# Row norms' roots and reciprocals as a power of -0.5 on GpSimd, with the layer norms' shift and the end of the keys' rotation

### Which function is being tuned?

```python
def _layernorm(x, axis=-1, eps=1e-5):
    m = jnp.mean(x, axis=axis, keepdims=True)
    v = jnp.var(x, axis=axis, keepdims=True)
    return (x - m) / jnp.sqrt(v + eps)

def rmsnorm(x, g):                                   # EPS = 1e-06
    var = jnp.mean(x * x, axis=-1, keepdims=True)
    return x * jax.lax.rsqrt(var + EPS) * g

# x: (4, 2048, 2048), w_dq: 2048x768, w_dkv: 2048x512, w_kr: 2048x64
q = rmsnorm(x @ w_dq, g_q) @ w_uq
kv = rmsnorm(x @ w_dkv, g_kv)
k_pe = apply_rope((x @ w_kr)[:, :, None, :], cos, sin)
...
x = x + attention(_layernorm(x))
x = x + feed_forward(_layernorm(x))
```

### What does the change do?

The root on ScalarE, the reciprocal on VectorE and (for the layer norms) the shift on VectorE become instructions on GpSimd: an addition of epsilon, a power of -0.5, and the shift. The means of squares come out of the Square itself through its scale. The last two steps of the keys' rotation, a difference and a sum of 128x32, move to GpSimd too; the issues of the query weights' DMAs take their place between them, and `project_rest` waits for VectorE's two products alone. Two functions leave: ScalarE's `deviation` and VectorE's `shift`.

```diff
@@ gpsimd_program
-    for i in range(4):
+    def shift(n):
+        st = m.st[n % 3]
+        e.wait_ge(*s.dve.at("var", n))
+        if n >= 3:
+            e.wait_ge(*s.act.at("h", n - 3))
+        e.tensor_scalar(st[:, 26:27], st[:, 25:26], LN_EPS, None, ALU.add).then_inc(*pool.up("var and eps", n))
+        e.wait_ge(*pool.now())
+        e.tensor_tensor(st[:, 27:28], st[:, 26:27], m.less_half[:, :], ALU.pow).then_inc(*pool.up("rdev", n))
+        e.wait_ge(*pool.now())
+        e.tensor_scalar(st[:, 28:29], st[:, 24:25], st[:, 27:28], -1.0, ALU.mult, ALU.mult).then_inc(*pool.up("shift", n))
+    def kv_scale(n):
+        rs = m.rs[n % 2]
+        e.wait_ge(*s.act.at("kv squares", n))
+        if n >= 2:
+            e.wait_ge(*s.dve.at("kv", n - 2))
+        e.tensor_scalar(rs[:, 2:3], rs[:, 0:1], RMS_EPS, None, ALU.add).then_inc(*pool.up("kv mean square", n))
+        e.wait_ge(*pool.now())
+        e.tensor_tensor(rs[:, 4:5], rs[:, 2:3], m.less_half[:, :], ALU.pow).then_inc(*pool.up("kv scale", n))
...
+    def rotate_key(n):
+        e.wait_ge(*s.dve.at("k sin", n))
+        if n >= 2:
+            e.wait_ge(*s.pe.at("kv turned", n - 2))
+        e.tensor_tensor(m.kvn[n % 2][:, 0:32], m.ra[:, 0, :], m.ra[:, 3, :], ALU.subtract).then_inc(*pool.up("k lower", n))
+        e.tensor_tensor(m.kvn[n % 2][:, 32:64], m.ra[:, 1, :], m.ra[:, 2, :], ALU.add).then_inc(*pool.up("k rotated", n))
+    def query_columns(i):
         e.wait_ge(*s.pe.at("kv", i + 2 + i // 2))
         e.dma_start(out=m.wcq[:, 4 * i:4 * i + 4, :], in_=d.w_cq[:, 4 * i:4 * i + 4, :]).then_inc(*s.wcq_in[i].dma("cq"))
...
+    for n in range(4):
+        shift(n)
+    kv_scale(0)
+    rotate_key(0)
+    shift(4)
+    for n in range(2, 8):
+        if n - 1 in (2, 3, 5, 6):
+            query_columns((2, 3, 5, 6).index(n - 1))
+        kv_scale(n - 1)
+        rotate_key(n - 1)
+        if n + 3 < 10:
+            shift(n + 3)
+    for n in range(8, NT):
...
+        if n + 2 < NT:
+            shift(n + 2)
...
+        kv_scale(n)
+        if n < 10:
+            rotate_key(n)
+        cq_scale(n)
+        if n >= 10:
+            rotate_key(n)
@@ project_rest
-            t.wait_ge(*s.dve.at("k rotated", n - 1))
+            t.wait_ge(*s.dve.at("k sin", n - 1))
@@ vector_program
-    def shift(n):
-        st = m.st[n % 3]
-        v.wait_ge(*s.act.at("dev", n))
-        v.reciprocal(st[:, 27:28], st[:, 26:27]).then_inc(*dve.up("rdev", n))
-        after()
-        v.tensor_scalar(st[:, 28:29], st[:, 24:25], st[:, 27:28], -1.0, ALU.mult, ALU.mult).then_inc(*dve.up("shift", n))
@@ kv_rows (cq_rows alike)
-        v.wait_ge(*s.act.at("kv dev", n))
-        v.reciprocal(rs[:, 4:5], rs[:, 2:3]).then_inc(*dve.up("kv rdev", n))
-        after()
+        v.wait_ge(*s.pool.at("kv scale", n))
@@ rotate_key
+        else:
+            v.wait_ge(*s.pool.at("k rotated", n - 1))
...
-        v.tensor_sub(m.kvn[n % 2][:, 0:32], m.ra[:, 0, :], m.ra[:, 3, :]).then_inc(*dve.up("k lower", n))
-        v.tensor_add(m.kvn[n % 2][:, 32:64], m.ra[:, 1, :], m.ra[:, 2, :]).then_inc(*dve.up("k rotated", n))
@@ scalar_program
-    def deviation(n):
-        a.wait_ge(*s.dve.at("var", n))
-        a.activation(st[:, 26:27], st[:, 25:26], AF.Sqrt, bias=m.epsln[:, 0:1]).then_inc(*act.up("dev", n))
@@ kv_root (cq_root alike)
-        a.activation(m.kvn[n % 2][:, RD:RD + KVL], kv_bank(m, n)[:, :], AF.Square, accum_out=rs[:, 0:1]).then_inc(*act.up("kv squares", n))
-        after()
-        a.activation(rs[:, 2:3], rs[:, 0:1], AF.Sqrt, scale=1.0 / KVL, bias=m.epsrms[:, 0:1]).then_inc(*act.up("kv dev", n))
+        a.activation(m.kvn[n % 2][:, RD:RD + KVL], kv_bank(m, n)[:, :], AF.Square, scale=float(KVL ** -0.5),
+                     accum_out=rs[:, 0:1]).then_inc(*act.up("kv squares", n))
```

More of the change, by code:

```diff
@@ L162, in memory @@
     m.epsln = sb("epsln", [128, 1], F32)
-    m.epsrms = sb("epsrms", [128, 1], F32)
+    m.less_half = sb("less_half", [128, 1], F32)
     m.sgate_c = sb("sgate_c", [128, NH], F32)
@@ new lines, in kv_scale, with cq_scale @@
+    def kv_scale(n):
[6 more added lines that the diff above has]
+        e.tensor_tensor(rs[:, 4:5], rs[:, 2:3], m.less_half[:, :], ALU.pow).then_inc(*pool.up("kv scale", n))
+    def cq_scale(n):
+        rs = m.rs[n % 2]
+        e.wait_ge(*s.act.at("cq squares", n))
+        e.tensor_scalar(rs[:, 3:4], rs[:, 1:2], RMS_EPS, None, ALU.add).then_inc(*pool.up("cq mean square", n))
+        e.wait_ge(*pool.now())
+        e.tensor_tensor(rs[:, 5:6], rs[:, 3:4], m.less_half[:, :], ALU.pow).then_inc(*pool.up("cq scale", n))
@@ L456, in gpsimd_program @@
+    def rotate_key(n):
[5 more added lines that the diff above has]
+    def query_columns(i):
         e.wait_ge(*s.pe.at("kv", i + 2 + i // 2))
         e.dma_start(out=m.wcq[:, 4 * i:4 * i + 4, :], in_=d.w_cq[:, 4 * i:4 * i + 4, :]).then_inc(*s.wcq_in[i].dma("cq"))
-    e.wait_ge(*s.pe.at("kv", 8))
@@ L459, in gpsimd_program @@
-    e.dma_start(out=m.wuv[:, :, :], in_=d.w_uv).then_inc(*s.wuv_in.dma("uv"))
+    for n in range(4):
[11 more added lines that the diff above has]
+    for n in range(8, NT):
+        if n == 8:
+            kv_scale(n - 1)
+            rotate_key(n - 1)
+        if n + 2 < NT:
+            shift(n + 2)
+        if n == 8:
+            e.wait_ge(*s.pe.at("kv", 8))
+            e.dma_start(out=m.wuv[:, :, :], in_=d.w_uv).then_inc(*s.wuv_in.dma("uv"))
+        kv_scale(n)
[4 more added lines that the diff above has]
+            rotate_key(n)
@@ L569, in project_rest @@
         if n >= 8:
-            t.wait_ge(*s.dve.at("k rotated", n - 1))
+            t.wait_ge(*s.dve.at("k sin", n - 1))
         elif n >= 2:
-            t.wait_ge(*s.dve.at("k rotated", n - 2))
+            t.wait_ge(*s.dve.at("k sin", n - 2))
         if n in (8, 9):
@@ L589, in turn_kv @@
         t.wait_ge(*s.dve.at("kv", n))
-        t.wait_ge(*s.dve.at("k rotated", n))
+        t.wait_ge(*s.pool.at("k rotated", n))
         if n > 8:
@@ L839, in vector_program @@
     v.memset(m.epsln[:, :], LN_EPS).then_inc(*dve.up("eps"))
-    v.memset(m.epsrms[:, :], RMS_EPS).then_inc(*dve.up("eps"))
+    v.memset(m.less_half[:, :], -0.5).then_inc(*dve.up("eps"))
     after()
@@ L898, in rotate_key @@
     def rotate_key(n):
-        v.wait_ge(*(s.act.at("cq dev", n) if n >= 10 else s.pe.at("key part" if n >= 8 else "projected", n)))
+        v.wait_ge(*(s.act.at("cq squares", n) if n >= 10 else s.pe.at("key part" if n >= 8 else "projected", n)))
         if n == 0:
             v.wait_ge(*dve.at("cos"))
+        else:
+            v.wait_ge(*s.pool.at("k rotated", n - 1))
         kr = key_part(m, n).rearrange("p (two f) -> p two f", two=2)
@@ L905, in rotate_key @@
         v.tensor_tensor(m.ra[:, 2:4, :], kr, m.sin[:, n, :].unsqueeze(1).to_broadcast([128, 2, 32]), ALU.mult).then_inc(*dve.up("k sin", n))
-        after()
-        v.tensor_sub(m.kvn[n % 2][:, 0:32], m.ra[:, 0, :], m.ra[:, 3, :]).then_inc(*dve.up("k lower", n))
-        v.tensor_add(m.kvn[n % 2][:, 32:64], m.ra[:, 1, :], m.ra[:, 2, :]).then_inc(*dve.up("k rotated", n))
     def cq_rows(n):
         rs = m.rs[n % 2]
-        v.wait_ge(*s.act.at("cq dev", n))
-        v.reciprocal(rs[:, 5:6], rs[:, 3:4]).then_inc(*dve.up("cq rdev", n))
-        after()
+        v.wait_ge(*s.pool.at("cq scale", n))
         if n >= 10:
@@ L932, in vector_program @@
     v.tensor_mul(m.t1[:, :, :], m.tk[:, :, :], m.tk[:, :, :]).then_inc(*dve.up("sine squared"))
-    shift(0)
     stats(1)
-    shift(1)
     turned_last(0)
@@ L950, in vector_program @@
     stats(2)
-    shift(2)
     stats(3)
     turned_last(2)
-    shift(3)
     v.wait_ge(*s.gkv_in.at("g kv"))
@@ L960, in vector_program @@
         turned_last(n + 1)
-        shift(n + 2)
         kv_rows(n - 1)
@@ L1149, in scalar_program @@
     a.activation(m.tk[:, :, :], m.ta[:, :, :], AF.Sin, scale=0.25).then_inc(*act.up("sine"))
-    def deviation(n):
-        st = m.st[n % 3]
-        a.wait_ge(*s.dve.at("var", n))
-        a.activation(st[:, 26:27], st[:, 25:26], AF.Sqrt, bias=m.epsln[:, 0:1]).then_inc(*act.up("dev", n))
     def normalise(n):
         st = m.st[n % 3]
-        a.wait_ge(*s.dve.at("shift", n))
+        a.wait_ge(*s.pool.at("shift", n))
         if n >= 2:
@@ L1186, in cq_root @@
             a.wait_ge(*s.pe.at("cq turned", n - 2))
-        a.activation(m.cqn[n % 2][:, :], m.ps_cq[:, 0:QL], AF.Square, accum_out=rs[:, 1:2]).then_inc(*act.up("cq squares", n))
-        after()
-        a.activation(rs[:, 3:4], rs[:, 1:2], AF.Sqrt, scale=1.0 / QL, bias=m.epsrms[:, 0:1]).then_inc(*act.up("cq dev", n))
+        a.activation(m.cqn[n % 2][:, :], m.ps_cq[:, 0:QL], AF.Square, scale=float(QL ** -0.5),
+                     accum_out=rs[:, 1:2]).then_inc(*act.up("cq squares", n))
     def value_rows(n):
@@ L1194, in value_rows @@
         a.activation(m.v[:, hg * 4:(hg + 1) * 4, kc, 0:VD], m.ps_v[1][:, :].rearrange("p (h f) -> p h f", h=4), AF.Copy).then_inc(*act.up("v", n))
-    deviation(0)
     normalise(0)
```

(19 more changed lines are left out.)

### What did one profiled run look like?

One profiled execution on the slowest core, in us unless ns is written; L12 is line 12 of the kernel. 1 busy time (PEld: TensorE's weight loads), 2 busy tenths in 40 slices (PEclk: granted clock), 3 DMA queues, 4 the chain that ended last, 5 costly groups with the idle time before them and its releaser, 6 DMA issues.

```text
span 1539.4 us, 27871 instructions; the slowest of 8 cores (1535.7 to 1539.4 us)
## 1 busy us (share of the span) xinstructions
PE 1503.6 (98%) x8856; PEld 757.4 (49%) x8856; DVE 878.3 (57%) x1610; ACT 641.7 (42%) x1024; POOL 140.4 (9%) x323
## 2 busy tenths in 40 slices
PE   7899999999999999999999999999999999999998
PEld 5555544456666664444444444444444444444443
DVE  6855448555665534566676676766767634242412
ACT  4744326666666662226554555445554400000000
POOL 0000004124433440000000000000000000000000
PEclk9999999999999999999999999999999999999999
DMA  9961051002131226445655555565555597767651
GB/s 215 243 150 49 1 92 32 15 15 43 30 56 29 34 66 178 171 159 160 185 186 168 164 167 180 182 184 165 165 168 189 174 292 232 232 187 228 189 162 55
DMA packets 58252, 215.14 MB, mean 140 GB/s; under 512 B 7424, under 2 KB 7680, under 8 KB 53376
## 3 DMA queue, kind: packets, MB, share of 16 engines
q1 hardware_dynamic: 42848, 164.34, 34.0%
q0 software_dynamic: 5904, 32.25, 10.3%
q10 hardware_dynamic: 9360, 16.78, 3.9%
HBM read 219.34 MB, written 16.78 MB: 153 GB/s over the span
## 4 chain that ended last, share of the span: by engine, by line
PE 90%; DVE 3%; DMA 2%; issue 2%; ACT 2%; DVEq 0%; POOL 0%; ACTq 0%; SPq 0%; POOLq 0%
PE ps_m__59 L1440 4%; PE ps_m__58 L1440 4%; PE ps_m__55 L1440 4%; PE ps_m__56 L1440 4%; PE ps_m__60 L1440 4%; PE ps_m__57 L1440 4%; PE ps_m__54 L1440 4%; PE ps_m__61 L1440 4%; PE ps_cx__41 L812 3%; PE ps_f__45 L724 3%; PE ps_cq__30 L581 2%; PE ps_v__28 L617 2%; PE ps_y__64 L1513 2%; PE ps_y__66 L1513 2%; PE ps_y__62 L1513 2%
## 5 line engine op out<-in xcount | busy, mean ns | idle before, releaser
L1540 DVE TENSOR_SCALAR ring<-stg 128x1024 bf16<-128x1024 int32 x88 | 59.2, 692 | 158.8 <-PE ps_y__65 L1513 89.5
L500 POOL TENSOR_TENSOR p<-p,mask__2 128x64 bf16<-128x64 bf16 (+1 forms) x256 | 95.5, 377 | 151.6 <-ACT p L1297 148.2
L1730 ACT ACTIVATE gate<-c,sgate_c__8 128x512 bf16<-128x512 f32 x88 | 63.3, 719 | 87.7 <-DVE c L1646 59.7
L1581 DVE TENSOR_TENSOR wc<-b,wc 128x1024 bf16<-128x1024 bf16 x132 | 90.5, 685 | 10.3 <-ACT b L1721 7.7
L1721 ACT ACTIVATE wc<-stg 128x1024 bf16<-128x1024 int32 x88 | 92.1, 1047 | 0.0
L1721 ACT ACTIVATE b<-stg 128x1024 bf16<-128x1024 int32 x88 | 92.0, 1045 | 0.0
L812 PE MATMUL ps_cx__41<-v,p 128*128 128x129 bf16 x832 | 87.8, 220 | 0.6 <-POOL p L500 0.3
L812 PEld LDWEIGHTS ps_cx__41<-v,p 128*128 128x128 bf16 x832 | 61.2, 97 | 38.1 <-issue 9.6
L1440 PE MATMUL ps_m__57<-xc,wc 128*128 128x512 bf16 x320 | 75.6, 379 | 0.5 <-DVE c L1629 0.5
L1297 ACT ACTIVATE p<-ps_s__42 128x512 bf16<-128x512 f32 (+3 forms) x128 | 61.8, 482 | 32.9 <-PE ps_s__42 L783 23.2
L1591 DVE SCALAR_TENSOR_TENSOR act<-c,sup_c__9,gate 128x512 bf16<-128x512 f32 x88 | 66.1, 752 | 16.3 <-DVE c L1659 4.5
(11 more groups left out here) (384 smaller groups left out, 2955.9 us busy)
## 6 DMA issues: line engine op xcount, KB each, us to landing
stg<-wg SPq DMA_DIRECT2D x88, 512.0 KB, 6.5
stg<-wu SPq DMA_DIRECT2D x88, 512.0 KB, 6.7
stg<-wd SPq DMA_DIRECT2D x88, 512.0 KB, 5.6
x<-x_oth SPq DMA_DIRECT2D x8, 1024.0 KB, 9.4
x<-x_own SPq DMA_DIRECT2D x8, 1024.0 KB, 12.3
wo_sb<-w_o POOLq DMA_DIRECT2D x16, 512.0 KB, 5.2
x1t<-x_own SPq DMA_DIRECT2D x8, 1024.0 KB, 5.8
x_scr<-x1t POOLq DMA_DIRECT2D x8, 1024.0 KB, 4.6
```

Of the source, the lines that this page charges most:

```text
L500: e.tensor_tensor(m.p[:, i % PRING, z0:a0 + 64], m.p[:, i % PRING, z0:a0 + 64], m.mask[:, 64 + z0 - a0:128], ALU.mult).then_inc(*pool.up(" ...
L1540: v.tensor_scalar(m.ring[j % RING][:, :], m.stg[n % STG][:, :], -128.0, None, ALU.add).then_inc(*dve.up("cast", n))
L1581: v.tensor_tensor(slot(m, i, r)[:, :], x[:, :], y[:, :], op).then_inc(*dve.up("mix", i, r))
L1730: a.activation(m.gate[:, b, ta * 512:(ta + 1) * 512], c[:, :], AF.Silu, scale=m.sgate_c[:, i + b:i + b + 1]).then_inc(*act.up("silu", i, w ...
```

### What were the times without the change?

| | before |
|---|---|
| time, median of 3 runs | 1541.48 us (1540.86 to 1542.0) |
| span of the profiled execution, slowest core | 1539.4 us (cores 1535.7 to 1539.4 us) |
| TensorE busy | 1503.6 us, 98% |
| VectorE busy | 878.3 us, 57% |
| ScalarE busy | 641.7 us, 42% |
| GpSimd busy | 140.4 us, 9% |
| 0 to 40 us: TensorE, VectorE, ScalarE, GpSimd busy | 32.02, 27.30, 17.58, 2.94 us |
| 40 to 70 us | 27.09, 24.32, 22.70, 2.12 us |
| 70 to 100 us | 26.89, 19.02, 18.80, 0.53 us |
| 100 to 130 us | 28.09, 18.13, 12.62, 0.00 us |
| 130 to 160 us | 29.48, 15.37, 12.48, 0.00 us |

### What did the forecast say?

TensorE was taken to bound the kernel nearly everywhere, with VectorE's loop setting the pace in the tiles of keys and values alone. Gains of 1 + 0.7 + 1.3 us, about 3 us, gave 1538.7 us, range 1533.5 to 1547 us.

### Faster or slower?

Change in run time: +0.71%.

| | before | after |
|---|---|---|
| time, median | 1541.28 us | 1553.1 us |
| ratio | | 1.0071, 95% interval 1.0055 to 1.0087 |
| span of the profiled execution, slowest core (core 5) | 1539.4 us | 1550.1 us |
| GpSimd busy | 140.4 us | 194.7 us |
| VectorE, ScalarE busy | 878.3, 641.7 us | 863.6, 627.8 us |

One of the changed kernel's four runs (1672.85 us) fell in a slower state with a lower clock on one die, as a few runs of the other kernels did; the ratios leave such runs out, and without it the changed kernel's median is 1552.96 us.

A forecast was written before the change was run, and what follows sets the result against it.

The forecast's parts named there:

- GpSimd's chain of shift, DMA issue and scale: Tiles of keys and values alone: replaces 1.6 us of VectorE's loop, taking 1.6 us without the issue, 2.1 us with it.
- The rest of the loop: VectorE, from scaling the projected rows to the next variance's end: 4.16 us, less about 0.4 us of rotation steps, leaves 3.8 us.
- the step of the loop: VectorE, from one variance to the next in tiles of keys and values alone: from 5.76 us to 5.4 to 5.9 us.
- The rival named, a slow power: A power of 1 us or more, twice in the loop: eight tiles lose about 1.4 us apiece, 1551 us; slower had chance 0.25.
- Value copies in the core's own tiles: VectorE no longer waits for the root ahead of them, so most of TensorE's 1.5 us wait goes; 1.3 us in the sum.
- The second layer norm: It hides behind the output projection, so the change gains at most 0.5 us there.
- The gains forecast in the loop: Tiles of keys and values alone: about 0.2 us less per tile, 1 us in all.
- the longest wait for normalised rows: TensorE's longest such wait, 3.1 us, shrinks by about 0.7 us as ScalarE loses the root of 0.29 us.

### Why was the prediction wrong?

The forecast was 1538.7 us, about 3 us faster; measured were 1553.1 us, a ratio of 1.0071 to the kernel before. The main cause is the order of GpSimd's queue in two places: in VectorE's loop, and ahead of the queries' weights. With the scale of the projected rows moved ahead of the next shift the kernel took 1546.78 us, with the query weights' issues moved ahead of the last query scale 1548.01 us, and with both 1541.16 us, no different from before, though every power stayed on GpSimd.

- **The mechanism of the first loss was in the prediction, with its terms too small.** It put GpSimd's chain of shift, DMA issue and scale into VectorE's loop, at 1.6 us without the issue and 2.1 us with it, and took the order of that chain as given, though the scale's inputs are ready before the variance. Measured from the variance's end to the scaling were 2.78 us (65.39 to 68.17) and 3.65 us (57.98 to 61.63). The five instructions take 0.22, 0.57, 0.27, 0.22 and 0.57 us, 1.85 us together instead of 1.1 us: the power is 0.57 us where 0.25 us was assumed. The six handovers take 2.78 - 1.85 = 0.93 us, some 0.15 us each, where 1.6 us had room for five of 0.1 us. The issue adds 0.87 us instead of 0.53 us: it takes 0.64 us itself, and 0.21 us pass ahead of it. The rest of the loop, forecast at 3.8 us, measured 3.76 us (61.63 to 65.39). So the step of the loop became 6.55 to 7.40 us where 5.4 to 5.9 us were forecast.
- **The second loss wasn't foreseen: the sum had no term for it.** The prediction treated the issues on GpSimd as a part of the loop alone. The queries' weights are issued on the same queue, and the change put the last query scale and key rotation ahead of them: 2.84 us instead of 0.39 us after the last squares began. TensorE then waited 3.5 us. After that wait the granted clock was lower: 0.74 on average from 235 to 240 us and 0.58 from 240 to 245 us, so much of the second stretch ran at the lower level, 1.2 GHz, and 128x512 matmuls took up to 634 ns instead of 379 ns. The 24 matmuls behind the wait took 7.93 us (238.59 to 246.52) against 5.36 us before (229.87 to 235.23), 2.6 us more. TensorE itself came to the queries only 5.1 us later, the first issue 7.85 us later, and the transfer that TensorE waited for had had 1.5 us to spare before the change. Moving the issues alone brought 5.1 us back.
- **The rival named, a slow power, was the right side with half of the reason.** It was priced at 1 us or more, for 1551 us; that this is near the measured time is luck, as it put a loss of some 11 us into the loop alone, and mending the loop alone brought 6.3 us back. The power took 0.57 us; with a product of 0.19 us in its place, the root left out, the kernel took 1547.15 us, 6.0 us less. So a cheaper operation would have hidden much of the loss, but the order of the two places removed all of it with the powers kept.
- **Value copies in the core's own tiles: right in direction.** TensorE's wait for them from 0 to 160 us fell from 1.5 to 0.7 us, and from the turning of tile 10 to the queries it took 136.5 us after the change against 137.5 us before, on every core: 1 us, where 1.3 us were forecast. The second layer norm was forecast at 0.5 us at most: TensorE's lag behind the kernel before goes from 11.3 us at the output projection's first matmul (586.2 against 574.9 us) to 10.0 us at its last (703.9 against 693.9 us) and 10.6 us at the kernel's last matmul (1545.4 against 1534.8 us), a gain of 0.7 us that stays. No run changes this layer norm alone.

**The gains forecast in the loop come only with the order mended, and are lost again behind it.** Forecast were about 0.2 us less per tile, 1 us in all (its steps of 5.4 and 5.9 us, four of each, make 0.1 us per tile), and 0.7 us less of the longest wait for normalised rows. The prediction took VectorE's loop for the pace, at 5.76 us. But VectorE already stood waiting for TensorE's turned rows before the change, 0.26 us in one tile and 0.48 us in the next, and the steps differed by turns: the next one was 5.96 us (67.66 to 73.62). From the timeline of the kernel before, VectorE:

```profile
62.43 0.69 DVE L885 COPY hT<-ps_h__26 128x1024 bf16<-128x1024 bf16 x1 [0.26 <-PE ps_h__26 L528]
...
73.62 0.26 DVE L871 BATCH_NORM_AGGREGATE st__14<-st__14 128x2 f32<-128x24 f32 x1
```

With both moves the step is 5.74 us and VectorE stands 1.37 us; TensorE's own cycle of turning, VectorE's copy and projection sets that pace. From the turning of tile 4 to that of tile 9 TensorE took 28.3 to 28.4 us on all eight cores before, 35.0 to 35.1 us after the change, and 27.0 to 27.1 us with both moves. So the loop cost 6.7 us; mended, it gains 1.3 us. Of these, 0.5 us come in four steps and 0.8 us in the wait for normalised rows ahead of tile 9, which was 3.1 us before, 5.4 us after the change and 2.3 us with both moves.

Behind the loop, with both moves, TensorE waits 0.7 to 3.5 us on every core for the weights of the query columns, and on no core before. Their last issue stands in the same queue of GpSimd: about 2.5 us ahead of the turning of tile 9 with both moves (74.12 against 76.57 us on the slowest core), about 10 us ahead before (67.87 against 77.83 us). No run moves these issues; that they keep the kernel with both moves from being faster is read from the traces and not shown by a run.

The tables below are TensorE's windows on core 5, before and after: stretch, length, busy time (matmuls), granted clock, DMA share, GB/s.

Before:

```profile
40.00:70.00 30.00, 27.09 (x263) 0.95 0.99 243
70.00:100.00 30.00, 26.89 (x227) 0.94 0.92 219
...
200.00:250.00 50.00, 48.25 (x265) 1.00 0.54 95
```

After:

```profile
40.00:70.00 30.00, 24.81 (x226) 0.94 0.84 224
70.00:100.00 30.00, 23.32 (x215) 0.89 0.83 191
...
200.00:250.00 50.00, 45.03 (x231) 0.93 0.59 95
```

The two losses stand apart in them: TensorE is busy 2.3 and 3.6 us less in the 60 us that hold the loop, and 3.2 us less in the 50 us around the queries.

### What carries over to other kernels?

When work moves to an idle engine, write down that engine's queue as a chain. An instruction whose inputs are ready early belongs ahead of one that waits for the other engine's latest result; otherwise the two become one chain in that engine's loop. Then follow every DMA that the same queue issues, to the stage behind: a transfer with little slack pays for each instruction put ahead of its issue, and TensorE pays again in clock after the wait. Small instructions are priced by their own time and a handover each, here 0.2 to 0.6 us and about 0.15 us, not by their one column.

### What did the runs show of the hardware that was not expected?

A power of one column took 0.57 us on GpSimd against 0.19 us for a product of the same shape; from its start to that of the next instruction the two took 0.74 us (58.58 to 59.32) and 0.36 us (63.00 to 63.36). And a power stretched when VectorE worked on SBUF tensors at the same time. The timeline of the changed kernel near its start:

```profile
21.01 0.68 DVE L987 TENSOR_TENSOR trig<-trig,trig 128x512 f32<-128x512 f32 x1
21.07 1.18 POOL L463 TENSOR_TENSOR st__15<-st__15,less_half__7 128x1 f32<-128x1 f32 x1
```

The power began 0.06 us after VectorE's product of two SBUF tensors and ended at 22.25 us, which is that product's end (21.69) and 0.56 us more. Another, begun 0.30 us after a VectorE product (14.59 and 14.29 us), took 0.82 us and ended 0.43 us after that product, so it did not stand for the whole of the overlap. Beside VectorE's statistics, which read one SBUF tensor, it took its 0.57 us (at 61.08 us with the scale moved ahead). The Trainium skill, SBUF — State Buffer, "Who interferes with whom", says that the ports which VectorE and GpSimd share are an exclusive lock and not a division of bandwidth; the trace agrees in the first of these powers, with 1.18 us in place of 0.57 us. From 40 us on no power of the first stage took over 0.57 us, so this is not the cause of the loss.
